# Moving the sum of tokens and first attention from the first routing stage into the windowed-attention stage

**Trace summary.** The page is one execution under the profiler, slowest core; times in us unless marked ns, Lnnn a source line. Parts: engine busy times, 40 slices in busy tenths (PEclk is TensorE's granted clock), DMA queues, the critical chain, the costliest instruction groups (busy, mean ns, idle before and its releaser), DMA issues. The chain is left out here.

```text
span 5565.0 us, 134545 instructions
## 1 busy us (share of the span) xinstructions
PE 5221.0 (94%) x49324; PEld 3514.6 (63%) x49324; DVE 4482.6 (81%) x8920; ACT 3620.3 (65%) x6690; POOL 1563.4 (28%) x2072
## 2 busy tenths in 40 slices
PE   7999757999998989999999999999999996899998
PEld 6777546999997854444444444444444445699998
DVE  7888776555556679999999999999999977655554
ACT  5777553333334548988888898888888885333332
POOL 4555544333330000111111111111111115433332
PEclk9999978999999979999999999999999998999999
DMA  2222392222227962333333333333333324222221
GB/s 76 79 79 79 104 274 92 91 88 88 88 68 249 331 202 71 92 90 90 88 91 90 90 88 93 90 90 87 93 91 88 85 73 141 72 91 89 88 87 48
DMA packets 460826, 582.06 MB, mean 105 GB/s; under 512 B 89426, under 2 KB 339676, under 8 KB 454248
## 3 DMA queue, kind: packets, MB, share of 16 engines
q1 hardware_dynamic: 434696, 510.71, 30.8%
q0 software_dynamic: 24576, 64.56, 3.6%
q10 hardware_dynamic: 1120, 1.07, 0.1%
HBM read 372.15 MB, written 220.19 MB: 106 GB/s over the span
## 5 line engine op out<-in xcount | busy, mean ns | idle before, releaser
L1815 ACT ACTIVATE at_p<-at_psE 128x512 f32<-128x512 f32 x4096 | 2142.3, 601 | 261.7 <-PE at_psE L1948 207.0
L1860 DVE TENSOR_REDUCE at_best<-at_psM 128x1 f32<-128x512 f32 x3328 | 2046.7, 678 | 16.1 <-PE at_psM L1922 7.0
L1948 PE MATMUL at_psE<-at_q,at_k 50*128 50x512 f32 x4096 | 1317.4, 439 | 26.3 <-DMA at_q<-at_nm_lo 24.2
L1922 PE MATMUL at_psM<-at_k,at_q 48*128 48x512 f32 x4096 | 1320.7, 441 | 20.2 <-DMA at_k<-scratch_qk 16.6
L1958 PE MATMUL at_psO<-at_p,at_v 128*17 128x256 f32 x16384 | 1159.1, 383 | 1.9
L1948 PEld LDWEIGHTS at_psE<-at_q,at_k 50*128 50x128 f32 x4096 | 650.7, 185 | 448.9 <-ACT at_p L1815 290.8
L1122 ACT ACTIVATE e_h_hi<-e_psH 128x512 fp32r<-128x512 f32 x512 | 305.8, 597 | 913.6 <-PE e_psH L90 913.6
L1196 DVE SCALAR_TENSOR_TENSOR e_h_lo<-e_psH,e_h_hi 128x512 fp32r<-128x512 f32 x512 | 354.0, 691 | 589.0 <-ACT e_h_hi L1122 589.0
L1922 PEld LDWEIGHTS at_psM<-at_k,at_q 48*128 48x128 f32 x4096 | 640.7, 186 | 290.2 <-DVE at_best L1860 129.8
L1958 PEld LDWEIGHTS at_psO<-at_p,at_v 128*17 128x17 f32 x16384 | 345.7, 96 | 559.7 <-issue 307.4
L90 PE MATMUL e_psE<-e_w_hi,e_h_hi 128*128 128x256 f32 x2048 | 582.4, 284 | 0.0
(11 more groups left out here) (209 smaller groups left out, 8344.2 us busy)
## 6 DMA issues: line engine op xcount, KB each, us to landing
e_w_raw<-in_w SPq DMA_DIRECT2D x64, 1024.0 KB, 6.3
at_q<-scratch_qk SPq DMA_DIRECT2D x768, 64.0 KB, 2.7
at_k<-scratch_qk SPq DMA_DIRECT2D x756, 64.0 KB, 2.2
scratch_qk<-cp_qkh SPq DMA_DIRECT2D x64, 512.0 KB, 4.2
scratch_qk<-cp_qkl SPq DMA_DIRECT2D x64, 512.0 KB, 4.9
scratch_ot<-at_oT SPq DMA_DIRECT2D x128, 256.0 KB, 2.5
scratch_v<-cp_va SPq DMA_DIRECT2D x32, 544.0 KB, 5.9
at_v<-scratch_v SPq DMA_DIRECT2D x126, 136.0 KB, 2.6
```

The lines of the kernel that those rows point to most:

```text
L1815: nc.scalar.activation(P[:, u, :], bank(pp, u), ACT.Exp, scale=HD ** -0.5).then_inc(p_ready, 1)
L1860: nc.vector.reduce_max(best[j % 2][:, h, a:a + 1, qt], psM[:, bank:bank + 1, :], AX_X).then_inc(m_taken, 1)
L1922: nc.tensor.matmul(psM[:, bank, :], Q[j][r, 128 * qt:128 * qt + 128], K[j][r, 512 * h:512 * h + 512], start=True, stop=True).then_inc(m_do ...
L1948: nc.tensor.matmul(bank(pp, u), K[j][r, 128 * kc:128 * kc + 128], Q[j][r, 512 * half:512 * half + 512], start=True, stop=True).then_inc(e_ ...
```

**Timings so far.**

| | before |
|---|---|
| time, median of 3 runs | 5554.82 us (5554.31 to 5555.63) |
| profiled execution, its own time | 5566.75 us |
| span of its trace | 5565.0 us |
| busy PE / DVE / ACT / POOL | 94% / 81% / 65% / 28% |

**Task.**

```python
x = hidden_states                               # (16, 1024, 256) float32
x = x + attn_a(layernorm(x), w_qkv, b_qkv)      # windowed attention, 16 heads of 16
x = x + ffn(layernorm(x), Wg, w1, w2)           # top-1 routing to 16 experts, capacity 1024
x = x + attn_b(layernorm(x), w_qkv_b, w_o)      # full attention over 1024 tokens
x = x + ffn(layernorm(x), Wg, w1, w2)
...
# attn_a: windows of 32 tokens (the second halves of the groups of 64 attend among themselves, rolled)
qkv = (hidden_states @ w_qkv.T + b_qkv).reshape(b, n, 3, h, d).transpose(2, 0, 3, 1, 4)
...
out = out.transpose(0, 2, 1, 3, 4).reshape(b, n, h * d)   # (b, h, group, place, d) read as (b, n, 256)
```

**Modification.** The windowed stage no longer copies the tokens to `x_by_place`. Per batch entry it loads the tokens (`XS`) and the stored attention (`AS`), and VectorE adds them in six pieces of channels (three or two of 16 channel blocks each): four at the ends of the steps of the next batch's second group, two in the first two steps of the group after it. SyncE stores the sum as `x1`. The last batch entry is added whole after the last division. VectorE and SyncE unroll two pairs of groups ahead of their loop instead of one. The first routing stage loads `x1` with three buffers and has no sum, no attention load and no store; its code is that of the second one, with tokens by place.

```diff
-def window_attention_stage(nc, T, x, wT, bias, att, x_by_place):
+def window_attention_stage(nc, T, x, wT, bias, att, x1):
...
+    NB = NG // 2
+    CHANNELS = [(0, 3), (3, 6), (6, 9), (9, 12), (12, 14), (14, 16)]
+    PIECES = len(CHANNELS)
     xg_ = x.rearrange("(g t p) d -> g p t d", t=4, p=128)
     xv = x.rearrange("(g t p) d -> g t p d", t=4, p=128)
-    xb = x_by_place.rearrange("(q p h t) d -> h q t p d", p=128, h=2, t=4)
+    xb = x.rearrange("(b t p) d -> b p t d", t=8, p=128)
+    x1b = x1.rearrange("(b p t) d -> b p t d", t=8, p=128)
+    attb = att.rearrange("b a (A c) m -> a b A (c m)", c=16)
     ag = att.rearrange("b a (u t p) m -> u a b p t m", u=2, t=4, p=128)
...
+        XS = sb("xs", [128, 8, D], F32)
+        AS = sb("as", [128, 16, 8, 16], F32)
+        SUM = sb("sum", [128, 8, D], F32)
...
-                sp.dma_start(row(xb[s], i), row(xv, g)).then_inc(x_copied, 16)
                 if not (isinstance(g, int) and g == 0):
                     store(g - 1, 1 - s, i if s == 1 else i - 1)
+                if s == 0 and not (isinstance(i, int) and i < 2):
+                    store_sum(i - 2)
+                if s == 0 and not (isinstance(i, int) and i < 1):
+                    load_batch(i - 1)
 
             def store(g, s, i):
                 sp.wait_ge(o_used, 4 * g + 4)
                 for a in range(2):
                     sp.dma_start(row(ag[s, a], i), AT[s][:, :, 128 * a:128 * a + 128]).then_inc(att_stored[s], 16)
-            groups(sp, NG, group)
+
+            def load_batch(b):
+
+                after(sp, sum_ready, b * PIECES)
+                T.settle(sp)
+                sp.dma_start(XS[:], row(xb, b)).then_inc(xs_loaded, 16)
+                for s in range(2):
+                    sp.wait_ge(att_stored[s], b * 32 + 32)
+                    T.settle(sp)
+                for a in range(2):
+                    sp.dma_start(AS[64 * a:64 * a + 64].rearrange("p c j d -> p (c j d)"), row(attb[a], b)).then_inc(as_loaded, 16)
+
+            def store_sum(b):
+
+                sp.wait_ge(sum_ready, b * PIECES + PIECES)
+                T.settle(sp)
+                sp.dma_start(row(x1b, b), SUM[:]).then_inc(sum_stored, 16)
+            groups(sp, NG, group, 2)
             store(NG - 1, 1, NG // 2 - 1)
-            for s in range(2):
-                sp.wait_ge(att_stored[s], 32 * (NG // 2))
-            sp.wait_ge(x_copied, 16 * NG)
+            store_sum(NB - 2)
+            load_batch(NB - 1)
+            sp.wait_ge(last_sum_ready, 1)
+            sp.dma_start(x1b[NB - 1], XS[:]).then_inc(sum_stored, 16)
+            sp.wait_ge(sum_stored, 16 * NB)
...
+            def add_tokens(b, piece):
+
+                if piece == 0:
+                    dve.wait_ge(xs_loaded, b * 16 + 16)
+                    T.settle(dve)
+                    dve.wait_ge(as_loaded, b * 32 + 32)
+                    T.settle(dve)
+                    after(dve, sum_stored, b * 16)
+                    T.settle(dve)
+                c = slice(*CHANNELS[piece])
+                by_channel = lambda v: v.rearrange("p t (c d) -> p t c d", d=16)
+                nc.vector.tensor_tensor(by_channel(SUM[:])[:, :, c], by_channel(XS[:])[:, :, c],
+                                        AS[:, c].rearrange("p c t d -> p t c d"), ALU.add).then_inc(sum_ready, 1)
...
+                    if s == 1 and not (isinstance(i, int) and i < 1):
+                        add_tokens(i - 1, t)
+                    if s == 0 and t < 2 and not (isinstance(i, int) and i < 2):
+                        add_tokens(i - 2, 4 + t)
+            groups(dve, NG, group, 2)
             weights_by_key(4 * NG - 1, 1)
+            add_tokens(NB - 2, 4)
+            add_tokens(NB - 2, 5)
             divide(4 * NG - 2, 0)
             divide(4 * NG - 1, 1)
+            dve.wait_ge(xs_loaded, NB * 16)
+            dve.wait_ge(as_loaded, NB * 32)
+            whole = XS[:].rearrange("p t (c d) -> p t c d", d=16)
+            nc.vector.tensor_tensor(whole, whole, AS[:].rearrange("p c t d -> p t c d"), ALU.add).then_inc(last_sum_ready, 1)
...
-def routing_stage(nc, T, R, stage, x, Wg, att=None, x_out=None):
+def routing_stage(nc, T, R, stage, x, Wg, by_place):
...
-    xg_ = x.rearrange("(g t p) d -> g p t d" if att is None else "(g p t) d -> g p t d", t=TI, p=128)
-    XB = 3 if att is None else 2
-    if att is not None:
-        attg = att.rearrange("b a (A c) m -> b a A (c m)", c=16)
-        xog = x_out.rearrange("(g p t) d -> g p t d", t=TI, p=128)
+    xg_ = x.rearrange("(g p t) d -> g p t d" if by_place else "(g t p) d -> g p t d", t=TI, p=128)
+    XB = 3
...
-            for g in range(NG):
-                if att is not None:
-                    sp.wait_ge(xo_ready, g + 1)
-                    sp.dma_start(xog[g], XO[g % 3][:]).then_inc(xo_stored[g % 3], 16)
-                if here(g + XB):
-                    if att is None:
-                        sp.wait_ge(xn_ready, g + 1)
-                    load(g + XB)
-            if att is not None:
-                for r in range(3):
-                    sp.wait_ge(xo_stored[r], 16 * len(range(r, NG, 3)))
+            for g in range(NG - XB):
+                sp.wait_ge(xn_ready, g + 1)
+                load(g + XB)
...
-            def add_attention(q):
-
-                dve.wait_ge(x_loaded[q % XB], 16 * (q // XB + 1))
-                dve.wait_ge(att_loaded[q % 2], 32 * (q // 2 + 1))
-                after(dve, xo_stored[q % 3], 16 * (q // 3))
-                after(dve, xn_ready, q - 2)
-                by_slice = lambda v: v.rearrange("p t (c d) -> p t c d", d=16)
-                nc.vector.tensor_tensor(by_slice(XO[q % 3][:]), by_slice(X[q % XB][:]), A[q % 2][:].rearrange("p c t d -> p t c d"),
-                                        ALU.add).then_inc(xo_ready, 1)
...
-        window_attention_stage(nc, T, x, wqkv_aT, bqkv_a, att, x_by_place)
-        routing_stage(nc, T, R, "r1", x_by_place, wg, att, x1)
+        window_attention_stage(nc, T, x, wqkv_aT, bqkv_a, att, x1)
+        routing_stage(nc, T, R, "r1", x1, wg, True)
         expert_stage(nc, T, R, "e1", x1, w1, w2)
         projection_stage(nc, T, "cp", x1, wqkv_bT, qk, v)
         attention_stage(nc, T, "at", x1, qk, v, ot, rd, woT, out)
-        routing_stage(nc, T, R, "r2", out, wg)
+        routing_stage(nc, T, R, "r2", out, wg, False)
```

**After the run.** The edit hardly moved the run time (-0.17%).

The changed kernel took 5552.95 us (median of 20 runs, 5547.08 to 5557.76) against 5561.60 us of the kernel before in 20 runs (5552.91 to 5575.54; the three runs listed ahead are among them). The ratio is 0.9983 with a 95% interval of 0.9976 to 0.9989: 0.17% faster, or 8.65 us between the medians. The profiled execution took 5554.14 us, with a span of 5552.4 us.

A forecast was written before the change was run, and what follows sets the result against it. Routing was taken as held by VectorE awaiting attention, the windowed stage by TensorE, busy 37.24 of 39.30 us. Routing -70, steady groups +12 and end +11.5 gave -46.5 us: 5508 us, range 5488 to 5532.

The forecast's parts named there:

- Routing without the sum becomes as short as the second routing stage: First routing stage: without sum, attention load and store it takes about the second one's time, minus 70 us, all on the path.
- The steady groups get 0.75 us longer per batch: Windowed stage, steady state: added VectorE work partly reaches TensorE, 0.75 us on each of 16 batches, plus 12 us.
- VectorE has 4.49 us left in two groups: Windowed stage: of 39.30 us per two groups VectorE has 4.49 us left, so a batch's added 2.7 us fits.
- The end costs 11.5 us: End of windowed stage: attention lands, is loaded again, summed and stored before routing; two legs and 2.29 us, plus 11.5 us.
- such a leg: End of windowed stage: from a store's issue to the next stage's first load, 4.6 us; two more were forecast.
- The sum: Whole kernel: routing -70, steady groups +12, end +11.5, together -46.5 us, so 5508 us.
- The other way that was named: Whole kernel slower: windowed stage +43 us, end +11.5, routing gives back only 36.7; about 5573 us; chance of slower 0.03.

**Why the prediction was wrong.**

The main cause of the small gain: the late load of the attention in the windowed stage, which took back 21.3 us. The routing stage gave 71.6 us; the windowed stage with its end took 58.0 us of them: 21.3 us the late load, 14.0 us the time of the pieces (the six VectorE additions per batch that make the sum), 18.4 us the longer end, and 4.2 us a remainder. A gain of 46.5 us, to 5508 us (5488 to 5532), was forecast, with a chance of 0.04 for a change within 0.2%; the median came to 5552.95 us, 0.17% faster, and the spans differ by 12.6 us.

Where the groups of the windowed stage got longer than in the kernel before, in us, from the starts of GpSimd's additions (the stage has 32 groups, two to a batch; the 26 in the middle are VectorE's loop):

| kernel | first four groups | 26 groups of the loop | last two | all |
|---|---|---|---|---|
| the changed kernel | 5.2 | 27.7 | 6.6 | 39.6 |
| each piece one token in eight | 4.4 | 14.6 | 6.6 | 25.6 |
| loads left out for all batches but the first and the last | 5.1 | 11.7 | 1.5 | 18.3 |
| both of these | 3.7 | 0.7 | -0.2 | 4.2 |
| one token in eight loaded ahead of the attention | 4.3 | 14.8 | 0.7 | 19.8 |

- **Routing without the sum becomes as short as the second routing stage, minus 70 us: right.** It took 162.5 us instead of 234.1. The 71.6 us are 34.9 more than VectorE's 36.7 us of sums, as the stage had been held by 3 MB of transfers a round too: the DMA engines' share was 0.98 to 1.02 from 672.9 to 800 us, an attention load landed 17.1 us (median) after its issue, and VectorE waited 40.0 us for it in 13 rounds.
- **The steady groups get 0.75 us longer per batch, 12 us in all: this is the step that failed.** The groups took 39.6 us more; in the loop alone it was 2.1 us per batch. The estimate weighed VectorE's added time against its idle time and took the operands as being there. For that time alone the size was near: with the loads left out, full pieces against pieces of one token in eight cost 11.0 us in the 13 batches of the loop, 0.85 each, and 14.0 us in the whole stage. But the 0.75 us had been put without a working, so that is a lucky guess. What was missing is the loads: leaving them out gave back 21.3 us, and 21.4 us where the pieces handled one token in eight. A batch's attention may be loaded only once it is stored, and its first piece comes one group's steps later; in that time 1 MB of sums goes out and 1 MB of tokens and 1 MB of attention come in, beside the groups' own transfers. The DMA engines are full for 15 us of it (share 1.04, 275 GB/s), and VectorE waits 17.5 us in 14 waits. With only one token in eight loaded ahead of the attention, all these waits were gone and the last group was done 19.8 us sooner. So the limit that slowed routing before was carried into the windowed stage.
- **That TensorE's clock could fall was no term of the sum.** Of the 21.3 us, 16.0 lie in the loop and 5.1 in the last two groups. There the late load left TensorE idle for 4.54 us, the granted clock went from 1.00 to 0.50, and the same matmuls kept it busy for 27.17 us instead of the 22.55 us of the kernel before. With one token in eight loaded ahead of the attention the clock stayed at 1.00 and these two groups took 31.87 us instead of 37.79. How the 5.1 us divide into wait and clock, no run separates.
- **VectorE has 4.49 us left in two groups, and 2.7 us of pieces fit with a little loss: right.** VectorE's busy time in two groups rose by 2.4 us, from 34.81 to 37.24. With the loads for the batches between left out, two groups took 40.20 us with full pieces and 39.31 with pieces of one token in eight, though VectorE was still idle for 3.0 us of the 40.20. The idle time is where no piece stands: where the pieces are, each delays the transpose behind it. GpSimd's waits for that transpose were 3.3 us in the kernel before, 43.1 with the loads left out and 59.5 in the changed kernel; the value matmuls' waits for GpSimd were 4.9, 18.9 and 32.9 us.
- **The end costs 11.5 us: too small by 7.** It cost 18.4 us. From the issue of the attention load to the sum 12.1 us passed, not the 4.6 us forecast for such a leg; the store of a sum and the load of the tokens, 2 MB, were issued just ahead. With these two issued before the last attention store it was 7.2 us, and the end was 5 us shorter.
- **The sum**: -71.6 + 39.6 + 18.4 = -13.6 us, and 1.0 us from all that follows, make the 12.6 us between the spans. The other way that was named, a slower kernel with VectorE's whole added time in the period (43 us) and a routing stage still held by its loads, didn't come: routing was freed in full, and the 39.6 us, though near the 43, are in the larger part the loads.

The remainder of 4.2 us was there also with both the later loads and seven eighths of each piece left out; 3.8 us of it lie in the one group with the first pieces, ahead of VectorE's loop. In that group TensorE paused for 1.92 us with nothing in the profile that it waited for, and its granted clock was 0.50 for 3 us behind it. The changed kernel shows the same. Why TensorE pauses there stays open.

The places are read from one profiled execution of each kernel, and the same groups differed by 2.2 us between two of them. The times alone are coarser: by their ratios, one token in eight per piece gave back about 18 us, leaving out the loads 17, both 28, one token in eight loaded ahead of the attention 17, each to about 10 us. So that the loads weigh more than the pieces rests on the traces, above all on the 13 like batches of the loop (16.0 against 11.0 us).

**What to carry to other kernels.**

When work is moved to another stage, its bytes move with it: beside the engine's idle time, count the bytes that must pass between the producer's store and the consumer's first use, and divide by the rate that the trace shows when the DMA engines are full (here 275 GB/s). Idle time of an engine summed over a period isn't room for an instruction; look at which wait ends next behind the place where it is put, and who waits there. What must happen after the last group (store, load, sum, store) should have nothing queued ahead of it that could have gone out earlier. A late operand costs more where TensorE has nothing else to do: here 5.1 us in the last two groups, where TensorE's granted clock fell too, against 1.2 us per batch in the loop.

**What the runs showed of the hardware.**

A piece of the sum of 128 x 384 elements, with two operands in SBUF, took 0.55 us in most places and 1.09 us as the fourth piece of a batch, in every one of the 13 batches of the loop. One such fourth piece starts at 371.28 us, 0.11 us after a GpSimd addition of 0.78 us; the addition had 0.67 us to run and the piece took 0.54 us longer. Four more of this shape started with a GpSimd operation under way that had 0.56, 0.41, 0.35 and 0.29 us to run; they took 0.42, 0.27, 0.21 and 0.16 us longer. Each is about 0.14 us less than the time that GpSimd still needed. Of the other 43 none started with more than 0.05 us of a GpSimd operation to run, and they took 0.55 to 0.56 us. So VectorE's sum waited until GpSimd was done. The Trainium skill, "SBUF — State Buffer", section "SBUF: two separate sides", states that a VectorE operation with two SBUF inputs and a GpSimd operation that reads SBUF take one port pair in turn, each for a whole instruction; the trace agrees, with these numbers. Over 13 batches it is an estimated 13 x 0.54 = 7 us of VectorE's time in the pieces. No run took it away by itself.

TensorE's granted clock fell from 1.00 to 0.50 within the windowed stage of the changed kernel, behind short stops of TensorE: in the group with the first pieces after a pause of 1.8 us, back at 1.00 some 3 us later, and in the last two groups after 4.54 us without a matmul. Behind each, value matmuls took nearly twice as long: 26 of them 1.91 us, where the kernel with the reordered end, at 1.00, took 1.06, and 32 of them 1.93 us instead of 1.08.
